# Doing a tile's last two operations one tile later in the third collection of a graph network

### What does this kernel compute?

```python
def _L2_gnn_ref(x, node_attr, ...):
    ...
    cnt = jnp.clip(jax.ops.segment_sum(jnp.ones(edge_dst.shape, x.dtype), edge_dst, num_segments=n), 1.0)
    def smean(v):
        s = jax.ops.segment_sum(v, edge_dst, num_segments=n)
        return s / cnt.reshape((n,) + (1,) * (v.ndim - 1))
    ...
    alpha = scal @ Wa * a * inv96
    out_s = scal @ Wl2_s * a * inv96
    out_v = jnp.einsum('num,uv->nvm', vec, Wl2_v) * a[..., None] * inv96
    conv = jnp.concatenate([out_s, out_v.reshape(n, 3 * MUL1)], axis=1)
    return sc + alpha * conv
...
x = _layernorm(x + _L2_gnn_ref(x, ...), axis=-1)
```

### Which lines change?

On VectorE, for L = 2 only, the sum with `x` and `bn_stats` of tile t - 1 move into the step of tile t: the sum behind the count, the statistics behind the reciprocal. After the last tile one more step does both for it. The arithmetic is the same.

```diff
+                    def late(op):
+                        if L == 2 and inside(t - 1, n):
+                            row = k.x[:, bass.ds(t - 1, 1), :].rearrange("p o c -> p (o c)")
+                            if op == 0:
+                                hold(v, k, taken, t)
+                                v.tensor_tensor(row, row, part[:, 1 - s, :], ALU.add).then_inc(summed, 1)
+                            else:
+                                hold(v, k, summed, t)
+                                v.bn_stats(stats[:, bass.ds(t - 1, 1), :].rearrange("p o c -> p (o c)"), row)
+
+                    if not inside(t, n):
+                        late(0)
+                        late(1)
                     if inside(t, n):
                         hold(v, k, product, t + 1)
...
                             v.tensor_scalar(count, po[:, s, D + 1:D + 2], 1.0, None, ALU.max).then_inc(small, 1)
+                            late(0)
                             hold(v, k, small, t * 4 + 1)
                             v.reciprocal(count, count).then_inc(small, 1)
+                            late(1)
                             hold(v, k, small, t * 4 + 2)
                             v.tensor_tensor(each, count, attr, ALU.mult).then_inc(small, 1)
                             hold(v, k, small, t * 4 + 3)
                             v.scalar_tensor_tensor(both, po[:, s, D:D + 1], each, each, ALU.mult, ALU.mult).then_inc(small, 1)
                             hold(v, k, small, t * 4 + 4)
                             v.scalar_tensor_tensor(part[:, s, :], po[:, s, 0:D], both, old[:, 0:D], ALU.mult, ALU.add).then_inc(taken, 1)
-                            hold(v, k, taken, t + 1)
-                            v.tensor_tensor(x, x, part[:, s, :], ALU.add).then_inc(summed, 1)
-                            hold(v, k, summed, t + 1)
-                            v.bn_stats(stats[:, bass.ds(t, 1), :].rearrange("p o c -> p (o c)"), x)
...
-                rounds(v, n, step, before=2 if heads else 0)
+                rounds(v, n, step, before=2 if heads else 0, after=1)
```

### Where does the old version spend its time?

How to read it: one execution, slowest core, us unless ns; L and a number is a source line. 1 busy time by engine, 2 the same in 40 slices (tenths; PEclk the granted TensorE clock), 3 DMA queues, 4 the chain that set the end, 5 groups by cost and what they waited for, 6 DMA issues and landing times. The chain is left out here.

```text
span 6619.7 us, 160960 instructions
## 1 busy us (share of the span) xinstructions
PE 4893.9 (74%) x45499; PEld 3808.5 (58%) x45500; DVE 4875.7 (74%) x11098; ACT 2088.4 (32%) x6090; POOL 4319.6 (65%) x4249
## 2 busy tenths in 40 slices
PE   5666667488888888888888577766667676787665
PEld 3444445277777777777777566644444454454444
DVE  5777776488888888888899745577777756666665
ACT  1000001266666666666666400300000021000001
POOL 5777775077777777776777155277777727777771
PEclk8888888699999999999999799888888888757777
DMA  3333332133333333333333166122222212222221
GB/s 105 90 88 90 89 89 69 41 92 93 91 91 91 91 91 91 90 91 90 91 91 91 49 184 185 49 71 70 70 70 70 70 34 68 67 67 67 67 67 35
DMA packets 401393, 545.13 MB, mean 82 GB/s; under 512 B 144934, under 2 KB 283318, under 8 KB 401180
## 3 DMA queue, kind: packets, MB, share of 16 engines
q0 software_dynamic: 193920, 331.22, 20.6%
q1 hardware_dynamic: 207388, 212.84, 11.3%
HBM read 464.79 MB, written 78.90 MB: 82 GB/s over the span
## 5 line engine op out<-in xcount | busy, mean ns | idle before, releaser
L785 POOL DMA_INDIRECT e_rows<-tab,e_idx x2424 | 2380.8, 982 | 809.4 <-issue 676.0
L1052 POOL DMA_INDIRECT acc<-tabx,a_idx x1616 | 1690.6, 1046 | 867.3 <-issue 467.9
L830 PE MATMUL e_wps<-e_w,e_hidT 64*128 64x192 f32 (+1 forms) x4848 | 809.5, 469 | 923.0 <-DVE e_hidT L899 922.1
L830 PEld LDWEIGHTS e_wps<-e_w,e_hidT 64*128 64x128 f32 x4848 | 554.4, 257 | 1134.7 <-DVE e_hidT L899 1015.5
L815 PE MATMUL e_win<-e_feat,e_ohy 128*32 128x96 f32 (+1 forms) x19392 | 1055.5, 337 | 26.0 <-DVE e_feat L893 25.8
L815 PEld LDWEIGHTS e_win<-e_feat,e_ohy 128*32 128x32 f32 x19392 | 725.2, 134 | 457.2 <-issue 318.8
L884 DVE TENSOR_TENSOR e_feat<-e_wps,e_rows 128x256 f32<-128x256 f32 x606 | 257.5, 425 | 916.4 <-DMA e_rows<-tab,e_idx 886.4
L893 DVE TENSOR_TENSOR e_feat<-e_wps,e_rows 128x384 f32<-128x384 f32 (+1 forms) x1616 | 721.9, 499 | 0.0
L1115 PE MATMUL a_c<-acc,a_buffer 128*128 128x64 f32 (+1 forms) x4848 | 625.0, 272 | 121.7 <-ACT a_buffer L1093 121.7
L1115 PEld LDWEIGHTS a_c<-acc,a_buffer 128*128 128x128 f32 (+1 forms) x4848 | 590.6, 192 | 143.7 <-issue 143.7
L804 ACT ACTIVATE e_idx<-src 128x4 int32 (+1 forms) x606 | 123.5, 205 | 1685.3 <-DMA e_rows<-tab,e_idx 1665.4
(11 more groups left out here) (250 smaller groups left out, 7829.7 us busy)
## 6 DMA issues: line engine op xcount, KB each, us to landing
h_d<-a_buffer SPq DMA_DIRECT2D x202, 322.0 KB, 2.6
s_hin<-h_d SPq DMA_DIRECT2D x202, 322.0 KB
e_rows<-tab,e_idx POOLq DMA_INDIRECT x2424
e_ein<-in_e64T SPq DMA_DIRECT2D x202, 128.0 KB
acc<-tabx,a_idx POOLq DMA_INDIRECT x1616
a_ein<-in_e_h SPq DMA_DIRECT2D x202, 64.0 KB
e_ein<-in_e16T SPq DMA_DIRECT2D x202, 32.0 KB
tab<-p_rows SPq DMA_DIRECT2D x36, 160.0 KB
```

The source lines that it names most:

```text
L785: pool.indirect_dma_start(out=rows[:, s, t, :], out_offset=None, in_=k.tab0, in_offset=bass.IndirectOffsetOnAxis(ap=idx[:, s, t:t + 1], ax ...
L830: mm = pe.matmul(wps[:, e, 2 * u + j, 0:WC], hidT[half, edges], w2[half, :], start=True, stop=True)
L1052: pool.indirect_dma_start(out=rows[:, b, q, :], out_offset=None, in_=table, in_offset=bass.IndirectOffsetOnAxis(ap=idx[:, b, end, q:q + 1] ...
```

### What were the times without the change?

| | us |
|---|---|
| time, median of 3 runs (lowest, highest) | 6624.37 (6623.48, 6624.71) |
| the profiled execution: its own time | 6621.51 |
| the profiled execution: span of the trace | 6619.7 |
| VectorE (DVE) busy, whole span | 4875.7 (74%) |
| TensorE (PE) busy, whole span | 4893.9 (74%) |
| VectorE's first `c_part` to the start of its last `bn_stats` in the third collection | 5335.6 to 5407.6 |

### What happened to the run time?

The edit hardly moved the run time (-0.2%).

| | before | after |
|---|---|---|
| median of 22 runs each (lowest, highest), us | 6623.46 (6619.65, 6633.46) | 6611.18 (6605.72, 6617.37) |
| ratio after to before, 95% interval | | 0.998 [0.9974, 0.9986] |
| the profiled execution: its own time, us | 6621.51 | 6610.58 |
| the profiled execution: span of the trace, us | 6619.7 | 6608.8 |
| the third collection, from VectorE's first operation in it to the first of the norm, us | 5328.48 to 5408.69: 80.2 | 5331.48 to 5395.23: 63.8 |

What follows compares the result with a forecast made beforehand. The prediction took VectorE's chain to bound the third collection, just above TensorE's floor of 2.21 us per tile. Tiles of about 2.34 us instead of 2.954 us gave 24 x 0.61 = 14.7 us, so 6610 us, between 6605 and 6617.

Steps and rivals of the forecast that it cites:

- VectorE sets the pace there; TensorE's floor is 2.21 us per tile: Third collection, 25 tiles: VectorE takes 2.954 us per tile; TensorE's floor, read from the fourth collection, caps the gain at 18 us.
- The count fits into the wait between the write of part and the sum, the reciprocal into the wait between the sum and the statistics: VectorE's chain of seven operations in the third collection: no operation is removed, but waits are, by filling them with these two.
- The attr product follows the statistics by about 0.3 us instead of 0.91 us: VectorE in each tile of the third collection: the product with attr should start about 0.3 us after the statistics, not 0.91 us.
- A tile of 2.34 us, so 24 x 0.61 = 14.7 us: Third collection: a tile falls from 2.954 us to 2.25 us, or about 2.34 us with the loop, gaining 14.7 us.
- All of it shows in the time, 6610 us: The stage ends and the next starts when VectorE ends, so the whole 14.7 us reaches the kernel's time, about 6610 us.
- It could end slower if the late sum had to wait behind the count for the next product: Product and VectorE chain would alternate in the third collection: perhaps 3.9 us a tile, 23 us more, 6647 us; slower 0.03.

### Why was the prediction right, and which size was off?

The main cause: in the third collection VectorE runs one chain of dependent operations per tile, and the change took two of its seven links, the count and the reciprocal, off that chain by running them in waits that the other links have anyway. A tile went from 2.954 to 2.308 us. Over 24 distances that is 15.5 us, and the stage shrank from 80.2 to 63.8 us.

- *VectorE sets the pace there; TensorE's floor is 2.21 us per tile.* Right on the pace, a little low on the floor. With a third buffer for the product and the old order, TensorE ran further ahead, its first nine products 2.255 us apart, and the tile stayed at 2.96 us. That 2.255 us is TensorE's floor in this stage, and not the 2.21 us of the fourth collection. The change comes close to it: its first twelve products are 2.255 us apart too, the later ones 2.31 us, held back by VectorE, and TensorE was busy for 47.26 of the 48.0 us from 5342 to 5390 us. About 0.05 us of a tile is left to gain on VectorE.
- *The count fits into the wait between the write of part and the sum, the reciprocal into the wait between the sum and the statistics.* Right, and shown two ways. Leaving the two operations out of the old order took the tile from 2.95 to 2.39 us; leaving them out of the changed order took it only from 2.31 to 2.28 us. They cost 0.57 us of a tile where they are links and 0.025 us where they fill waits, or 0.055 us in the tiles of the loop. The last two numbers are a lower bound: without the two operations the changed order ran at TensorE's floor of 2.255 us, so what VectorE alone would have saved is not shown.
- *The place between them matters, not the delay.* The prediction built its sum on that without saying it. With the sum and the statistics a tile late, but in one block ahead of the next count, the tile took 2.90 us and the time was that of before (ratio 0.9999). With the statistics alone a tile late, and so only the count off the chain, it took 2.68 us, a little under half of the change.
- *The attr product follows the statistics by about 0.3 us instead of 0.91 us.* Right: 0.29 us.
- *A tile of 2.34 us, so 24 x 0.61 = 14.7 us.* Slightly under: 2.308 us, 24 x 0.65 = 15.5 us. The prediction allowed the same 0.09 us per tile for the turn of the loop before and after, as what was left of 2.954 us beside a chain of 2.86 us. By the trace a turn cost 0.28 us before, 0.14 us per tile; the mean of 2.954 us hid it, because the first two distances and the last are 2.5 to 2.8 us. After the change the trace has 2.23 us from `c_part` to `c_part` within a turn of the loop (5370.50 to 5372.73 us), where the prediction had 2.25 us, and 2.38 us across a turn (5372.73 to 5375.11 us), so the turn costs 0.075 us per tile. The change thus also hid half of the loop's turn, which the prediction did not count.
- *All of it shows in the time, 6610 us.* The time was 6611.18 us, but the terms do not add up to it alone. The stage gave 16.5 us: 15.5 us from the tiles and 0.9 us from an earlier first tile, which the prediction did not have and which is not the change's doing: from VectorE's first operation of the stage to the first `c_part` it took 6.0 to 7.5 us in six traces of kernels that are alike up to there. The medians differed by 12.3 us; in the two traces the rest of the span was 5.5 us longer after than before, 3.0 us of it ahead of the stage. That the time came within 1.2 us of 6610 us is luck: a stage gain that was 1.8 us too small and scatter of the other sign. Whether it fell below 6611.1 us, which the prediction held a little likelier (0.54) than a time above it, was decided by the same scatter. In a second batch of runs the change was 18.9 us faster than the kernel before and the stage again 63.6 us long. Both intervals, 9 to 17 us and 11 to 23 us, hold the 16.5 us. In all seven comparisons with the kernel before, the median moved by what the stage shrank or grew in the trace to within 5 us, to either side. So the gain of the stage reaches the end as far as the scatter of the rest, several us from run to run, lets one see.
- *It could end slower if the late sum had to wait behind the count for the next product.* It did not: VectorE waited for a product only in the first tiles, because the product of the next tile is done before it is wanted, in most of the later tiles by 0.5 to 0.6 us (done at 5370.29 us, count at 5370.80 us).

The Trainium skill bears on two of these points. "VectorE: DVE Perf Modes", section "The DRAIN you can't avoid", says that a VectorE operation which reads what the one just ahead wrote can read stale data, and that a semaphore or one operation in between, among others, removes this. The kernel's waits are such semaphores, and no run here shows a stale read; by the trace of the kernel before four of them left 0.22 to 0.24 us of idle time in each tile of the loop, which an independent operation can use. The same section of the Trainium skill adds that a next operation that is not held starts earlier. Held means, by that page of the Trainium skill, section "Two Vector instructions with no wait between them", that it starts only when every earlier VectorE instruction has finished. The trace agrees for an operation that is not held: the reciprocal started at 5371.36 us, inside the sum that ran from 5371.12 to 5371.44 us.

### What carries over to other kernels?

When an engine that sets the pace shows the same short wait for itself at link after link of a chain (here 0.2 us, 22 times, at four links), look for independent work of the next or last tile and put it between the links. What it gains here is the distance between starts that the moved links took up, 0.57 us for two operations of 0.16 us each, and not their busy time, as long as no other engine is the limit: at 2.31 us a tile TensorE's 2.255 us is almost reached. Delaying the same work in one block gained 0.05 us of a tile here, and one more buffer for TensorE, which was not the limit, gained nothing.

### What did the runs show of the hardware?

TensorE's granted clock at the start of the stage set when the first tile came in the two traces of the result. By the windows view (us, PE busy and instructions, PEclk as a share of full speed, DMA share, GB/s), in the kernel before:

```profile
5328.40:5331.80 3.40, 3.40 (x16) 0.50 0.00 0
5331.80:5334.00 2.20, 2.20 (x13) 0.64 0.04 7
```

and in the kernel after:

```profile
5331.40:5334.70 3.30, 3.30 (x16) 0.52 0.00 0
5334.70:5336.10 1.40, 1.40 (x13) 1.00 0.06 12
```

In both TensorE had been idle for 1.72 us and then worked at half speed, 1.2 GHz. Before, it was still mostly there during the first product, which took 2.30 us; after, that product ran at 2.4 GHz and took 1.55 us. VectorE's first operation on a product came 5.9 us after the first transpose before and 5.0 us after it after the change, which is the 0.9 us named above. The change touches nothing ahead of that point, and what set the moment of the rise was not tried.
